# Attention in a transformer block: from one head at a time to four heads at a time, walked by key tiles

## The chip, the cores and the metric

The kernel runs on the 8 cores of one Trainium2 chip. Each core does the same program on its own data; the time is that of the slowest core, in microseconds (us), and lower is better. A core has TensorE (PE, matrix products into PSUM banks), VectorE (DVE), ScalarE (ACT), GpSimd (POOL) and SyncE (SP), which here only issues transfers (DMA). The engines run their own streams of instructions, each in the written order, and meet at semaphores: an instruction that waits holds up everything behind it on its engine.

## The reference, cut to what matters

```python
mod = silu(c) @ ada_w.T + ada_b            # six vectors: shift, scale, gate, twice
h = modulate(layernorm(x), shift_msa, scale_msa)
q, k, v = split_heads(h @ qkv_w.T + qkv_b) # 16 heads of 32
attn = softmax(where(mask, q @ k.T * 32**-0.5, -1e9))
x = x + gate_msa * ((attn @ v) @ proj_w.T + proj_b)
h = modulate(layernorm(x), shift_mlp, scale_mlp)
x = x + gate_mlp * (gelu(h @ fc1_w.T + fc1_b) @ fc2_w.T + fc2_b)
```

x is 4 x 1024 x 512 in float32. Two cores share a batch row: each has 512 queries of its own (`OWN`) and sees all 1024 keys.

## The kernel before

**Precision.** Products of x with weights, and scores, use operands split into a high and a low part (`_hi`, `_lo`), so that each product is three matmuls. The 16 heads are 4 groups of 4 (`G`, `HG`); a group's 128 columns of q and k come from three "pieces" of 12 matmuls each (`piece(g, c)`: c = 0 queries, 1 and 2 the two halves of the keys).

**Stacks.** Scores need the three terms stacked on 96 partitions: q_hi, q_hi, q_lo against k_hi, k_lo, k_hi, one stack for each head (`q_st`, `k_st`, two buffers each, by group). SP copies them there with 6 transfers a head from SBUF to SBUF (`stack_q`, `stack_k`). Rows 96 to 98 hold the mask and minus the row maximum, so that one matmul gives the shifted score.

**Maxima.** For each head PE computes the scores by queries (`query_scores`, 4 tiles of 128 queries x 1024 keys into `s_tile`), DVE takes the maxima (`maximum`), splits them into high and low (`split_maxima`, in SBUF), PE turns them into rows (`turn_maxima`), DVE copies those (`turn_out`) and SP puts them into the stack (`load_max_rows`). This runs two heads ahead (`LEAD = 2`).

**Attention by head.** For head i and each of 8 key tiles, `key_scores` gives a 128 keys x 512 queries tile in one of two `st_bank`s; ACT takes its exponential into `probs`; `weigh` multiplies four key tiles with `v_tok`, four products side by side in 32-column strips of `pv_bank`, and `copy_partial` (ACT) saves the sum. POOL adds up the probabilities (`sum_p`) for the denominators. After each group, `denominators` and `join_partials` (PE) reduce the sums, the inverse goes through DRAM (`SPREAD_AT`), `divide` (DVE) finishes `attn`.

**What sets the order.** The order of every engine is written out: between a head's 8 key tiles PE gets the next maxima (`SCORE_SLOTS`), the next pieces (`FILL`, `FILL_SLOTS`), and in heads 14 and 15 the output projection, one product in a slot (`PROJECT_SLOTS`). The first groups' pieces and the first two heads' maxima run ahead of the first head, between the value tiles (`value_tile`). After the last head come `tail_denominators` and `tail_ones`, DVE's `invert_late`, the projection of the last group, the second layernorm and the MLP, which this change doesn't touch.

## Time and profile before

| what | before |
|---|---|
| time, median of 3 runs | 334.4 us (333.38 to 334.65) |
| time of the profiled execution | 332.71 us |
| its span on the slowest core | 330.5 us (all cores 328.3 to 330.5) |
| PE / DVE / POOL / ACT busy | 298.7 / 221.9 / 200.6 / 156.8 us |
| chain that ended last | PE 72%, DVE 17%, DMA 4% |

The span runs from the first to the last instruction on the core; what lies around it is 2.2 us. A PE that is shown busy is not at its peak, since the ends of matmuls are modelled; the spacing of their starts is what counts. All times below are from the start of the span.

### The profile page before, as it was taken

To read this page: it belongs to the slowest core of one execution; us is meant where nothing else is said; L and a number is where in the kernel's file an instruction comes from. 1 tells how busy PE (TensorE), PEld (TensorE's weight loads), DVE (VectorE), ACT (ScalarE), POOL (GpSimd) and SP (SyncE) were. 2 spreads that over 40 slices of the span, in tenths; PEclk is the share of its full clock that TensorE was granted. 3 is DMA by queue.
4 is the path that set the end of the run, shared out by engine and by line. 5 is a ranking of instruction groups with operands and counts; after the bars stand their busy time and mean duration, and the time that the engine had idled before them with its cause. 6 is when DMAs were issued, how large, how long until landed. Compare 5 with 4: busy or idle time off the path is not lost.

```text
span 330.5 us, 3944 instructions; the slowest of 8 cores (328.3 to 330.5 us)
## 1 busy us (share of the span) xinstructions
PE 298.7 (90%) x1367; PEld 189.5 (57%) x1367; DVE 221.9 (67%) x301; ACT 156.8 (47%) x285; POOL 200.6 (61%) x119
## 2 busy tenths in 40 slices
PE   2368899989699899899998999999799999999995
PEld 2226787855346453555444433432388888888884
DVE  4869866987877978788678868905645971502524
ACT  1646806436556476466476768663537403204000
POOL 5335247707847686989799979999002994420600
PEclk9997999999989999999999999999999999999999
DMA  5997697603621092115233740026200303000002
GB/s 105 270 309 259 156 279 172 191 2 78 152 65 66 14 244 73 26 33 136 67 87 133 251 162 2 0 79 192 111 1 3 127 0 129 0 0 0 2 32 95
DMA packets 12677, 33.90 MB, mean 103 GB/s; under 512 B 3529, under 2 KB 4065, under 8 KB 11375
## 3 DMA queue, kind: packets, MB, share of 16 engines
q1 hardware_dynamic: 12658, 33.65, 35.5%
q8 instruction: 11, 0.18, 0.2%
q14 instruction: 8, 0.07, 0.1%
HBM read 22.98 MB, written 1.09 MB: 73 GB/s over the span
## 4 chain that ended last, share of the span: by engine, by line
PE 72%; DVE 17%; DMA 4%; ACT 2%; SPq 2%; issue 2%; DVEq 0%
PE s_tile L1341 13%; PE st_bank L1127 8%; PE s_tile L1112 8%; PE pv_bank L1140 7%; PE fill_bank L1077 7%; DVE neg_max L802 6%; PE st_bank L1334 5%; DMA wqk_raw<-in_wqk 4%; PE s_tile L1215 4%; PE s_tile L1334 3%; PE fill_bank L1334 2%; PE pv_bank L1334 2%; DVE max_cols L806 2%; PE pv_bank L1095 2%; PE fill_bank L1193 2%
## 5 line engine op out<-in xcount | busy, mean ns | idle before, releaser
L638 ACT ACTIVATE probs<-st_bank 128x512 f32<-128x512 f32 x128 | 72.2, 600 | 55.9 <-PE st_bank L1127 54.6
L802 DVE TENSOR_REDUCE neg_max<-s_tile 128x1 f32<-128x1024 f32 x64 | 76.1, 1214 | 9.2 <-PE s_tile L1112 9.2
L468 POOL TENSOR_TENSOR w_lo<-raw,w_hi 128x512 fp32r<-128x512 f32 x32 | 42.8, 1370 | 49.1 <-DVE w_hi L907 49.1
L1127 PE MATMUL st_bank<-q_st,k_st 99*128 99x512 f32 x128 | 53.8, 464 | 0.3 <-ACT probs L638 0.3
L476 POOL TENSOR_TENSOR sum_p<-probs 128x1024 f32<-128x1024 f32 x15 | 36.2, 2413 | 28.2 <-ACT probs L638 28.1
L1112 PE MATMUL s_tile<-k_st,q_st 97*128 97x512 f32 x128 | 42.0, 413 | 3.7 <-DVE neg_max L802 2.8
L1127 PEld LDWEIGHTS st_bank<-q_st,k_st 99*128 99x128 f32 x128 | 23.9, 189 | 34.8 <-ACT probs L638 22.9
L482 POOL TENSOR_TENSOR sum_p<-sum_p,probs 128x1024 f32<-128x1024 f32 x15 | 36.8, 2454 | 1.2
L479 POOL TENSOR_TENSOR sum_p<-sum_p,probs 128x1024 f32<-128x1024 f32 x15 | 36.2, 2416 | 1.9 <-ACT probs L638 0.9
L1140 PE MATMUL pv_bank<-probs,v_tok 128*32 128x512 f32 x256 | 35.6, 615 | 0.5
L1112 PEld LDWEIGHTS s_tile<-k_st,q_st 97*128 97x128 f32 x128 | 22.8, 191 | 10.8 <-DVE neg_max L802 4.9
L1341 PE MATMUL s_tile<-w_hi,u_lo 128*128 128x512 f32 x64 | 24.9, 389 | 0.0
L1341 PE MATMUL s_tile<-w_hi,u_hi 128*128 128x512 f32 x64 | 24.9, 389 | 0.0
L1341 PE MATMUL s_tile<-w_lo,u_hi 128*128 128x512 f32 x64 | 24.9, 389 | 0.0
L907 DVE CAST w_hi<-raw 128x512 fp32r<-128x512 f32 x20 | 21.3, 1128 | 0.0
L444 POOL TENSOR_TENSOR ada_buf<-ada_buf,silu_bc 128x512 f32<-128x512 f32 x11 | 14.8, 1378 | 10.1 <-DMA ada_buf<-in_ada 10.1
L698 ACT ACTIVATE u_hi<-st_bank,fc_bias 128x512 fp32r<-128x512 f32 x6 | 4.1, 691 | 29.2 <-PE st_bank L1334 29.2
L1023 DVE TENSOR_TENSOR u_lo<-st_bank,u_hi 128x512 fp32r<-128x512 f32 x6 | 4.0, 686 | 19.5 <-ACT st_bank L699 19.5
L1215 PE MATMUL s_tile<-w_proj,attn 128*128 128x512 f32 x32 | 15.8, 601 | 0.4 <-DVE attn L963 0.4
L814 DVE COPY max_rows<-s_tile 8x128 f32<-8x128 f32 x16 | 4.4, 278 | 15.7 <-PE s_tile L1118 15.7
L806 DVE CAST max_cols<-neg_max 128x4 fp32r<-128x4 f32 x16 | 14.6, 912 | 0.6
L1077 PE MATMUL fill_bank<-h_hi,wqk_hi 128*128 128x512 f32 x36 | 14.9, 414 | 0.0
(217 smaller groups left out, 578.9 us busy)
## 6 DMA issues: line engine op xcount, KB each, us to landing
raw<-in_wfc SPq DMA_DIRECT2D x8, 1024.0 KB, 5.2
ada_buf<-in_ada SPq DMA_DIRECT2D x8, 512.0 KB, 10.5
k_st<-k_hi SPq DMA_DIRECT2D x32, 128.0 KB, 2.4
wqk_raw<-in_wqk SPq DMA_DIRECT2D x4, 512.0 KB, 6.6
q_st<-q_hi SPq DMA_DIRECT2D x32, 64.0 KB, 2.0
k_st<-k_lo SPq DMA_DIRECT2D x16, 128.0 KB, 2.3
x_own<-in_x SPq DMA_DIRECT2D x2, 512.0 KB, 7.5
x_rest<-in_x SPq DMA_DIRECT2D x2, 512.0 KB, 15.2
```

The lines of the kernel that those rows point to most:

```text
L468: nc.gpsimd.tensor_tensor(lo[:, cols], raw[:, cols], hi[:, cols].bitcast(F32), ALU.subtract).then_inc(mlp_lo_ready, 1)
L476: nc.gpsimd.tensor_tensor(even_odd, probs[:, i % 2, 0:2, :], probs[:, i % 2, 2:4, :], ALU.add).then_inc(first_added, 1)
L479: nc.gpsimd.tensor_tensor(even_odd, even_odd, probs[:, i % 2, 4:6, :], ALU.add).then_inc(second_added, 1)
L482: nc.gpsimd.tensor_tensor(even_odd, even_odd, probs[:, i % 2, 6:8, :], ALU.add).then_inc(parts_summed, 1)
L638: nc.scalar.activation(probs[:, i % 2, kt, :], st_bank[kt % 2][:, :], ACT.Exp).then_inc(exp_done, 1)
L802: nc.vector.tensor_reduce(neg_max[:, i, qt:qt + 1], s_tile[qt % 2][:, :], AX_X, ALU.max, negate=True).then_inc(max_ready, 1)
L1077: last = nc.tensor.matmul(piece_place(g, c), w, h, start=n == 0, stop=n == len(products) - 1)
L1112: last = nc.tensor.matmul(s_tile[qt % 2][:, half * N:(half + 1) * N], q_st[buf][0:MAX_ROW, h, qt * P:(qt + 1) * P], k_st[buf][0:MAX_ROW, h ...
L1127: nc.tensor.matmul(st_bank[kt % 2][:, :], k_st[buf][0:ROWS, h, kt * P:(kt + 1) * P], q_st[buf][0:ROWS, h, :], start=True, stop=True).then_ ...
L1140: last = nc.tensor.matmul(pv_bank[j * HD:(j + 1) * HD, :], v_tok[:, kt, i * HD:(i + 1) * HD], probs[:, i % 2, kt, :], start=quad == 0, sto ...
L1334: last = nc.tensor.matmul(bank, w[c % 2][:, j, k, :], h[:, k, :], start=k == 0 and n == 0, stop=k == KT - 1 and n == TERMS - 1)
L1341: last = nc.tensor.matmul(big_banks[t], u[:, c % 2, j, t * P:(t + 1) * P], w[c % 2][:, j, :], start=c == 0 and j == 0 and n == 0, stop=c = ...
```

## The change

Attention now goes through a group's four heads together, key tile by key tile: a "slot" s is one (key tile, head) pair, s = 4 kt + h, 32 slots a group (`SLOTS`). The probabilities of four heads of one key tile are a slab; `probs` holds 4 slabs (`SLABS`). `weigh` takes the four heads of a slab into the four strips of `pv_bank`, which so gather the group's whole result: the partial sums and their joins are gone. POOL adds slabs, two heads at a time (`slab_added`); the last slab (the last three in the last group, `SUMMED`) goes straight from `probs` into the denominators on PE (`ones_product`). All 16 maxima of a group are turned at once (`TURN_SLOT`), and split into high and low as they leave PSUM (`turn_out`). Group 0's maxima run ahead of its first slot; group g+1's run in group g's slots 6 to 25 (`QUERY_SLOTS`), and the pieces of group g+2 in `PIECE_SLOTS`. Stacks of groups 1 to 3 are written to DRAM as a whole and read back, three transfers for each half of the keys and three for the queries.

```diff
+SLABS = 4
+SLOTS = TT * HG
+PIECE_SLOTS = {first + n: (c, 2 * n, 2) for c, first in ((1, 0), (2, 8), (0, 18)) for n in range(6)}
+QUERY_SLOTS = (6, 8, 9, 10, 11, 12, 13, 14, 16, 17, 18, 20, 21, 22, 24, 25)
+TURN_SLOT = 27
+DENOMINATORS_AT = (None, 1, 1, 2)
+SUMMED = (TT - 1, TT - 1, TT - 1, TT - 3)
+PROJECT_STEPS = {0: [(0, 0), (0, 1)], 1: [(0, 2), (0, 3)], 2: [(1, 0), (1, 1)], 3: [(1, 2), (1, 3)], 5: [(2, 0)], 6: [(2, 1)]}
+RESIDUAL_STEPS = {4: 0, 7: 1}
+ONES_STEPS = {6: TT - 3, 7: TT - 2}
...
+            def store_keys(g, half):
...
+                sp.dma_start(k_dram[g - 1, half, 0], k_hi[:, cols].bitcast(F32)).then_inc(keys_stored[half], 16)
+                sp.wait_ge(k_lo_ready, 2 * g + half + 1)
+                sp.dma_start(k_dram[g - 1, half, 1], k_lo[:, cols].bitcast(F32)).then_inc(keys_stored[half], 16)
...
+            def stack_keys(g, half):
+
+                if g >= 2:
+                    sp.wait_ge(st_full, SLOTS * (g - 2) + SLOTS // 2 * (half + 1))
+                sp.wait_ge(keys_stored[half], 32 * g)
+                for part, low in ((0, 0), (2, 0), (1, 1)):
+                    sp.dma_start(k_st[g % 2][part * HD:(part + 1) * HD, :, half * N:(half + 1) * N].bitcast(F32),
+                                 k_dram[g - 1, half, low].rearrange("(h p) s -> p h s", p=HD)).then_inc(keys_stacked[half], 16)
...
+            def load_max_rows(g):
+
+                sp.wait_ge(rows_ready, g + 1)
+                for row in range(2):
+                    sp.dma_start(q_st[g % 2][MAX_ROW + row:MAX_ROW + row + 1, :, :].bitcast(F32).rearrange("r h (t j) -> r (h t) j", j=P),
+                                 max_rows[:, row, :]).then_inc(rows_loaded, 16)
...
+            store_keys(1, 0)
+            stack_keys(1, 0)
+            load_max_rows(0)
+            store_keys(1, 1)
+            store_queries(1)
...
+            for g in range(G):
+                if g + 1 < G:
+                    stack_keys(g + 1, 1)
+                    stack_queries(g + 1)
...
                     sp.wait_ge(piece_full, 3 * G)
-                    load_raw(0)
                     sp.dma_start(w_proj[:, :, :], wproj).then_inc(wproj_loaded, 16)
...
+                    load_raw(0)
+                if g + 1 < G:
+                    load_max_rows(g + 1)
+                if g + 2 < G:
+                    store_queries(g + 2)
...
+                        nc.gpsimd.tensor_tensor(sum_p[:, heads, :], before, probs[:, (TT * g + kt) % SLABS, heads, :], ALU.add).then_inc(slab_added, 1)
...
+                    nc.scalar.activation(probs[:, (TT * g + kt) % SLABS, h, :], st_bank[s % 2][:, :], ACT.Exp).then_inc(exp_done, 1)
+                    if s == 0 and g == 0:
+                        queries_high(1)
...
+                    if s == 6 and g + 2 < G:
+                        keys_high(g + 2, 1)
...
-                nc.vector.tensor_copy(max_rows[:, i % 2, :], s_tile[1][0:2 * QT, 0:P]).then_inc(rows_ready, 1)
+                turned_maxima = s_tile[1][0:HG * QT, 0:P]
+                nc.vector.tensor_copy(max_rows[:, 0, :].bitcast(F32R), turned_maxima).then_inc(max_hi_ready, 1)
+                dve.wait_ge(max_hi_ready, g + 1)
+                nc.vector.tensor_tensor(max_rows[:, 1, :], turned_maxima, max_rows[:, 0, :], ALU.subtract).then_inc(rows_ready, 1)
...
+            for g in range(G):
+                if g == 0:
+                    queries_full(1)
+                    queries_split(1)
+                    late_modulation()
+                if g == 2:
+                    divide(0)
+                    gate_weights()
+                if g + 2 < G:
+                    keys_low(g + 2, 1)
+                    wqk_low(g + 2, 0)
+                if g + 1 < G:
+                    for m in range(HG * QT):
+                        maximum(g + 1, m)
...
+            for g in range(G):
+                for s in range(SLOTS):
+                    kt, h = divmod(s, HG)
+                    key_scores(g, s)
+                    if g + 2 < G and s in PIECE_SLOTS:
+                        fill(g + 2, s)
+                    if g + 1 < G and s in QUERY_SLOTS:
+                        query_scores(g + 1, QUERY_SLOTS.index(s))
+                    if h == 1 and TT * g + kt >= 1:
+                        weigh(TT * g + kt - 1)
+                        if kt == DENOMINATORS_AT[g]:
+                            denominators(g - 1)
+                        if g == G - 1:
+                            for piece_of in PROJECT_STEPS.get(kt, ()):
+                                project(*piece_of)
+                            if kt in RESIDUAL_STEPS:
+                                add_residual(RESIDUAL_STEPS[kt])
...
+                    if s == TURN_SLOT and g + 1 < G:
+                        turn_maxima(g + 1)
```

**Where the instructions stand.** First place: PE at the end of a unit of attention. Before, this is the border between heads 11 and 12; L1118 turns the maxima of head 13, L1112 are the scores for the first maximum of head 14, L1127 are key tiles of head 11 and, from the row that waits for the loaded rows, of head 12, L1140 is `weigh`.

```order
L1127 MATMUL st_bank<-q_st,k_st 128x512 [waits exp_done] x2
L1140 MATMUL pv_bank<-probs,v_tok 32x512 [waits partial_ready,exp_done]
L1140 MATMUL pv_bank<-probs,v_tok 32x512 x3
L1127 MATMUL st_bank<-q_st,k_st 128x512 [waits exp_done]
L1118 MATMUL s_tile<-ident,max_cols 8x128 [waits max_split,max_ready]
L1112 MATMUL s_tile<-k_st,q_st 128x512 [waits max_ready,stack_loaded2]
L1112 MATMUL s_tile<-k_st,q_st 128x512
L1127 MATMUL st_bank<-q_st,k_st 128x512 [waits exp_done,even_rows_loaded]
```

After, the same place is the border between groups 2 and 3: L1172 is the last maximum of group 3, L1181 turns all of them, L1195 are slots 26 to 31 of group 2 and then slot 0 of group 3, L1209 is `weigh`.

```order
L1172 MATMUL s_tile<-k_st,q_st 128x512 [waits max_ready]
L1172 MATMUL s_tile<-k_st,q_st 128x512
L1209 MATMUL pv_bank<-probs,v_tok 32x512 [waits exp_done]
L1209 MATMUL pv_bank<-probs,v_tok 32x512 x3
L1195 MATMUL st_bank<-q_st,k_st 128x512 [waits exp_done] x2
L1181 MATMUL s_tile<-ident,neg_max 16x128 [waits max_ready]
L1195 MATMUL st_bank<-q_st,k_st 128x512 [waits exp_done] x2
L1209 MATMUL pv_bank<-probs,v_tok 32x512 [waits exp_done]
L1209 MATMUL pv_bank<-probs,v_tok 32x512 x3
L1195 MATMUL st_bank<-q_st,k_st 128x512 [waits exp_done] x2
L1195 MATMUL st_bank<-q_st,k_st 128x512 [waits exp_done,rows_loaded]
```

Between the turn and the first key tile that needs its rows there was a whole head; now there are four key tiles and one `weigh`.

Second place: SP behind it. Before, the rows of heads 12 and 13 (L320) stand between transfers like this (L355 is an MLP weight, L409 the projection's weight, `den` and `inv` the denominators through DRAM):

```order
L320 DMA q_st<-max_rows 2x4x128 [waits rows_ready]
L400 DMA inv_dram<-den_cols 128x16 [waits cols_inverted]
L403 DMA den_inv<-inv_dram 32x512 [waits inv_stored]
L403 DMA den_inv<-inv_dram 32x512 x3
L409 DMA w_proj<-in_wproj 128x2048
L320 DMA q_st<-max_rows 2x4x128 [waits rows_ready]
L355 DMA raw<-in_wfc 128x2048
```

After, at the border between groups 1 and 2 (L350 are the rows of group 2, L445 the projection's weight, L412 an MLP weight, L325 the stores of group 3's queries, L335 and L343 the stacks of group 3):

```order
L363 DMA inv_dram<-den_cols 128x16 [waits cols_inverted]
L366 DMA den_inv<-inv_dram 32x512 [waits inv_stored]
L366 DMA den_inv<-inv_dram 32x512 x3
L445 DMA w_proj<-in_wproj 128x2048 [waits piece_full]
L412 DMA raw<-in_wfc 128x2048
L350 DMA q_st<-max_rows 1x16x128 [waits rows_ready]
L350 DMA q_st<-max_rows 1x16x128
L325 DMA q_dram<-q_hi 128x512 [waits q_late_hi_ready]
L327 DMA q_dram<-q_lo 128x512 [waits q_lo_ready]
L335 DMA k_st<-k_dram 32x4x512 [waits keys_stored1,st_full]
L335 DMA k_st<-k_dram 32x4x512 x2
L343 DMA q_st<-q_dram 32x4x512 [waits queries_stored,st_full]
```

The rows that the next slot 0 waits for have moved behind two transfers of 1 MB.

Third place: PE in the last group. Before, head 15 (L1215 is `project`, L1267 `add_residual`):

```order
L1127 MATMUL st_bank<-q_st,k_st 128x512 [waits exp_done]
L1215 MATMUL s_tile<-w_proj,attn 128x512 [waits attn_ready,wproj_gated]
L1127 MATMUL st_bank<-q_st,k_st 128x512 [waits exp_done]
L1267 MATMUL s_tile<-x_own,ident 128x512 [waits residual_ready]
L1127 MATMUL st_bank<-q_st,k_st 128x512 [waits exp_done]
```

After, group 3, key tiles 2 and 3 (L1252 is `project`, L1223 the denominators of group 2):

```order
L1195 MATMUL st_bank<-q_st,k_st 128x512 [waits exp_done] x4
L1209 MATMUL pv_bank<-probs,v_tok 32x512 [waits exp_done]
L1209 MATMUL pv_bank<-probs,v_tok 32x512 x3
L1223 MATMUL fill_bank<-probs,ones 32x512 [waits exp_done,den_copied]
L1223 MATMUL fill_bank<-probs,ones 32x512 x3
L1223 MATMUL fill_bank<-sum_p,ones 32x512 [waits slab_added]
L1223 MATMUL fill_bank<-sum_p,ones 32x512 x3
L1252 MATMUL s_tile<-w_proj,attn 128x512 [waits attn_ready,wproj_gated] x2
L1195 MATMUL st_bank<-q_st,k_st 128x512 [waits exp_done] x4
```

Where a key tile and a product took turns, four key tiles now stand in a row, and then all the other work of a slab.

## Rows read from the trace of the kernel before

**Rows 1.** The page, part 1: busy time, share of the span and instructions.

```profile
PE 298.7 (90%) x1367; PEld 189.5 (57%) x1367; DVE 221.9 (67%) x301; ACT 156.8 (47%) x285; POOL 200.6 (61%) x119
```

**Rows 2.** The page's costliest groups: busy us, mean ns, idle before and releaser.

```profile
L802 DVE TENSOR_REDUCE neg_max<-s_tile 128x1 f32<-128x1024 f32 x64 | 76.1, 1214 | 9.2 <-PE s_tile L1112 9.2
...
L482 POOL TENSOR_TENSOR sum_p<-sum_p,probs 128x1024 f32<-128x1024 f32 x15 | 36.8, 2454 | 1.2
...
L806 DVE CAST max_cols<-neg_max 128x4 fp32r<-128x4 f32 x16 | 14.6, 912 | 0.6
```

**Rows 3.** Timeline, start and length: first key tile, and the last denominators on DVE.

```profile
71.43 0.63 PE L1127 MATMUL st_bank<-q_st,k_st 99*128 99x512 f32 x2
...
225.71 0.72 DVE L882 STREAM_TRANSPOSE den_inv<-st_bank 128x512 f32<-128x512 f32 x1 [10.91 <-PE st_bank L1181]
```

**Rows 4.** The chain that ended last, in order of time: start, us, what.

```profile
46.94 2.72 PE fill_bank L1095 x12
...
71.05 0.70 ACT k_hi L559
71.77 0.75 DVE k_lo L792
...
98.06 0.99 PE pv_bank L1140 x8
...
99.95 0.69 PE fill_bank L1077 x3
100.75 0.47 PE s_tile L1112 x2
...
144.52 0.47 PE st_bank L1127 x2
...
162.67 1.85 PE fill_bank L1193 x16
```

**Rows 5.** Timeline: maxima without POOL's adds, and one head's turn into rows.

```profile
64.94 2.34 DVE L802 TENSOR_REDUCE neg_max<-s_tile 128x1 f32<-128x1024 f32 x2
...
184.27 0.27 PE L1118 MATMUL s_tile<-ident,max_cols 128*8 128x128 f32 x1 [0.20 <-DVE max_cols L808]
...
184.58 0.28 DVE L814 COPY max_rows<-s_tile 8x128 f32<-8x128 f32 x1 [0.45 <-PE s_tile L1118]
...
185.14 2.35 DVE L802 TENSOR_REDUCE neg_max<-s_tile 128x1 f32<-128x1024 f32 x2 [0.28 <-PE s_tile L1112]
```

**Rows 6.** Timeline: one key tile on PE and its exponential on ACT.

```profile
194.31 0.50 PE L1127 MATMUL st_bank<-q_st,k_st 99*128 99x512 f32 x1
...
194.84 0.60 ACT L638 ACTIVATE probs<-st_bank 128x512 f32<-128x512 f32 x1 [0.52 <-PE st_bank L1127]
```

**Rows 7.** SP's timeline: a store to DRAM and the load that waits for it.

```profile
133.51 0.57 SPq L394 DMA_DIRECT2D den_dram<-den_inv  x1
135.24 0.33 SPq L396 DMA_DIRECT2D den_cols<-den_dram  x1
```

**Rows 8.** DMA issues: count, KB each, median us from issue to landing.

```profile
raw<-in_wfc SPq DMA_DIRECT2D x8, 1024.0 KB, 5.2
...
fc_bias<-in_fc_b SPq DMA_DIRECT2D x1, 8.0 KB, 17.8
```

**Rows 9.** Windows: length, busy by engine, granted clock, DMA share, GB/s.

```profile
88.00:90.00 2.00, 0.17 (x2) 0.16 (x2) 1.65 (x2) 0.60 (x1) 1.92 (x2) 1.00 0.92 209
90.00:92.00 2.00, 2.00 (x7) 1.41 (x6) 1.52 (x3) 0.82 (x2) 1.91 (x1) 0.61 0.91 207
```

**Rows 10.** DVE's groups with two inputs in SBUF, as in rows 2.

```profile
L952 DVE TENSOR_TENSOR w_proj<-w_proj,gates 128x512 f32<-128x512 f32 x4 | 10.0, 2552 | 0.0
...
L866 DVE TENSOR_TENSOR wqk_lo<-wqk_raw,wqk_hi 128x512 fp32r<-128x512 f32 x4 | 6.4, 1610 | 0.0
```

**Rows 11.** Timeline: two neighbouring projection products in head 14.

```profile
205.45 1.02 PE L1215 MATMUL s_tile<-w_proj,attn 128*128 128x512 f32 x2
...
206.54 1.02 PE L1215 MATMUL s_tile<-w_proj,attn 128*128 128x512 f32 x2
```

794 lines of the change are left out of this document (374 added, 420 removed).

## The prediction

> **What bounds the kernel now.** The page first: PE is busy for 90% of the span, DVE for 67%, POOL for 61% [rows 1], so PE looks like the bound. But the price rows of the chain say otherwise for attention: a maximum's two score matmuls start 0.47 us apart from the next work, a key tile takes 0.235, three piece products 0.69, a `weigh` of four products 0.99 [rows 4]. A head without pieces is 8 x 0.235 + 4 x 0.47 + 2 x 0.99 = 5.7 us of PE, and attention from the first key tile at 71.4 to the last denominators at 225.7 [rows 3] takes 154.3 us for 16 heads, 9.6 each. What fills the rest is the loop through DVE. Its groups show it: 64 maxima at 1.21 us, and 16 splits of a 128 x 4 tile at 0.91 us each, though the same engine copies an 8 x 128 row tile out of PSUM in 0.28 [rows 2, 5]. So the reader sees two engines that take turns, PE and DVE, with POOL making one small DVE operation long. The question is what the change does to these turns, so I follow the time of four events: T0, T1, T2, T3, the first key tile of each group, and D, when the last denominators reach DVE. Behind D nothing changes, so the new time is the old one plus D - 225.7.
>
> **What is taken away.** DVE loses 16 splits and 16 row copies, 16 x (0.91 + 0.28 + 0.28) = 23.5 us (the split's subtraction counted like the copy, at most 0.28), and gets 4 x 2 operations like the copy from PSUM, 2.2 us. ACT loses 16 copies of partial sums, PE the joins. POOL's adds are 44 instead of 45 at 2.45 us [rows 2]: no change. All of it is worth something only where DVE or ACT is waited for, and the waits move.
>
> **Start, T0.** Value tiles 4 and 5 now run before the first maximum: the one before them ends at 49.66, each takes 2.72 [rows 4], so the first scores start at 55.1 and DVE 0.7 later (0.47 and the 0.2 to 0.28 that a waiting engine needs [rows 4, 5]). All 16 maxima of group 0 now come first: 16 x 1.17 [rows 5], one `keys_low` of 0.75 [rows 4] and 4 value sums, counted the same: 22.5 us, to 78.3. PE has 16 x 0.47 + 40 x 0.23 = 16.7 us in that time, so DVE sets it. On SP, `load_max_rows(0)` stands behind `stack_keys(1, 0)`, which waits until k_lo of group 1 (DVE's last operation but one, 77.1) is stored in DRAM: a store and the load behind it are 1.73 us apart [rows 7], so 78.8; five issues at 0.57 follow, the last starts at 81.1. It lands after some 1.7 like the store, at 82.8; behind the 768 KB before it, at the 209 GB/s that stacks of 32 partitions ran at [rows 9], 3.7 us long, at 84.2. I take T0 = 83.5. Before, it was 71.4, but with 8 of 64 maxima done, not 16.
>
> **Group 0, to T1.** The queries of group 1 go through a long round: the first exponential (0.54 + 0.60 [rows 6]), then q_hi and q_lo, some 0.7 each (priced by the k rows [rows 4]) = T0 + 2.5; PE waits for it with its first piece product. Then slots 0 to 5: 12 products 2.8, keys 1.2, `weigh` 0.99, so key tile 6 at T0 + 7.6. Stores and loads: store at T0 + 3.1 (0.6 for the issue ahead), landed at 4.8, six issues, the last landing at 8.4 if nothing queues, at 12 if 1.5 MB moves at 209 GB/s. DVE is not ready earlier anyway: after key tile 6 come its exponential, `keys_high` 0.70, `keys_low` 0.75 and `wqk_low` 1.61 [rows 10], that is 0.54 + 0.60 + 0.70 + 0.75 + 1.61 = 4.2, first maximum at T0 + 11.8. Then 16 x 1.21 + 2 x 0.75 = 20.9 on DVE; PE's share of slots 6 to 25 is 20 x 0.235 + 16 x 0.47 + 12 x 0.23 + 5 x 0.99 = 19.9, so DVE leads by little. Then the border: 0.2 wait, 0.31 turn, twice 0.28 for the two PSUM operations [rows 5], 0.57 for the first row, 1.73 for the second [rows 7]: 3.4 us, in which PE has only 4 key tiles and a `weigh` (2.4 at ACT's pace) and DVE nothing. T1 = 83.5 + 11.8 + 20.9 + 3.4 = 119.6.
>
> **Group 1, to T2.** Slots 0 to 5 carry pieces, two `weigh`s and the denominators of group 0 (1.85 [rows 4]): 6 x 0.69 + 2 x 0.99 + 1.85 = 8.0. The same 4.2, then 20.9 and an inversion of at most 0.3, then 3.4: T1 + 36.8 = 156.4. But here the rows stand on SP behind `w_proj` and `raw0`, 2 MB issued when the pieces are done (about 150). One MB lands in 5.2 us [rows 8], of which some 3.5 move data: the two are through by 159 or so. A load of 8 KB took 17.8 us at the start, issued behind megabytes [rows 8]. Bounds for the extra wait: 0 if the rows overtake, 4.5 if they queue to the end. I take 2.5: T2 = 158.9. The Trainium skill, page "DMA: Bandwidth & Descriptors", section "Queues, rings and completion order", says that each DMA engine consumes one issuer's descriptors in ring order; the 17.8 us agree, and by that rule the wait is 4.5 and the sum 2.0 us higher.
>
> **Group 2, to T3.** No pieces: slots 0 to 5 go at ACT's pace, 6 x 0.6 and one copy, then `weigh` and denominators, 7.0; 0.8 to the first maximum; 16 x 1.21 + 0.3 = 19.7; border 3.4. T3 = 158.9 + 30.9 = 189.8. `gate_weights` now stands before these maxima on DVE, 4 x 2.55 [rows 10]; it starts when `w_proj` is there and ends by about 166.5, just when the maxima could begin: hidden, at a price of up to 4 if `w_proj` is late.
>
> **Group 3, to D.** There are no maxima left, and the other work of each slab stands in one block after slot h = 1. Sum of PE: 32 keys 7.5, 8 `weigh`s 7.9, 10 projection products and 2 residuals at 0.86 (neighbours start 1.09 apart with a key tile between [rows 11]) 10.3, denominators and ones 3.7, behind the last key 3: 32.5 us if all overlaps, as heads 14 and 15 do. But with two banks, keys 2 and 3 of a slab are issued at the end of a block, key 0 of the next waits for the exponential of key 2 (0.54 + 0.60), key 1 for the next one (0.60 later) [rows 6]: 2.1 us from block to block, in which PE has 0.94 of work, and 2.7 where ACT also copies weights. Blocks 21.9, seven gaps 17.4, first keys 0.5, last denominators 2.8: 42.6. I take 40, near the serial end, since the written order leaves PE nothing else: D = 229.8.
>
> **The sum.** D - 225.7 = +4.1; with +0.5 for half clock: after a window with 0.17 us of PE work in 2 the granted clock read 0.61 in 90 to 92, most of it at 1.2 GHz instead of 2.4 [rows 9], and T0 and T2 have pauses of 2 to 4 us, mostly in front of work that waits anyway. That is 332.7 + 4.6 = 337.3 for an execution like the profiled one. The profiled one lies 0.5% under the median of 334.4; in the terms of the median it is 339.0. **I predict 339 us, slower by 1.4%.**
>
> **Rivals.** (a) *Slower still, chance 0.17:* the stacks move at 209 GB/s and hold up every border, the rows queue for the whole 4.5, and the clock is low after each pause. +1.5 at T0 and slot 6, +2 at T2, +2.5 of clock: 343 to 346. It speaks for it that 12 transfers of before filled the DMA engines to 0.92 [rows 9]; against it, that slots 0 to 5 give 7 us of cover. To it belongs `gate_weights`: the Trainium skill, page "SBUF — State Buffer", section "Who interferes with whom", says that a DVE operation with two inputs in SBUF is blocked by a POOL operation that reads there; 2.55 us [rows 10] agree, and POOL still adds slabs there.
> (b) *No change, chance 0.18:* the round trips are at their short ends: T0 -0.9, no queue at T2 -2.5, no low clock -0.5: 333 to 336.
> (c) *Faster, chance 0.25:* the last group runs at PE's own sum. If the slabs of group 3 take 4.1 us each instead of 5.0, D is 7.5 earlier and the time 331.5; together with one short round trip 329. For it speaks that DVE's 21 us are really gone and heads 14 and 15 had no gaps; against it the two banks. It decides at 4.2 us a slab: below that the kernel is faster.
> My case holds the remaining 0.40, with 336 to 343 as its own range.
>
> **Range and chances.** About 0.5% (1.7 us) is what a measurement of this kernel can tell from no change. From 330, a little into (c), to 346, the end of (a). Faster 0.25, same 0.18, slower 0.57 (0.40 + 0.17).
>
> **What would show it.** After: first key tile at 83 to 84; group starts some 36, 39 and 31 us apart; PE idle before slot 0 of each group, released by a DMA of rows; eight blocks in the last group with gaps of about 2 us, each ended by ACT; `max_rows` operations on DVE at 0.3 us. I am wrong if T0 comes before 80, if DVE's maxima run on through a border without a gap of some 10 us, or if the last group takes under 36 us.

## The result, and the profile after

The changed kernel takes **363.1 us** (median of 4 runs, 359.9 to 369.6) against 334.5 us before: the ratio is **1.0765, 95% interval 1.071 to 1.082**. The prediction was 339 us, slower by 1.4%, with a range of 330 to 346. The direction was right, the size far off. The profiled execution took 360.38 us, its slowest core a span of 358.6 (all cores 347.8 to 358.6, much wider apart than before's 328.3 to 330.5).

In some executions, whatever the kernel, the cores of a die show a lower granted clock; ratios leave those out (here 359.9 and 360.4 us are left), and where too few others were left for a ratio, the table below gives means over the undisturbed cores alone.

The page of the kernel after, part 1; it answers to [rows 1].

```profile
PE 307.7 (86%) x1325; PEld 191.9 (54%) x1325; DVE 198.3 (55%) x255; ACT 148.7 (41%) x269; POOL 194.0 (54%) x119
```

DVE lost 23.6 us, a little more than the 21.3 forecast. PE gained 9 us with 42 instructions fewer, the first hint that its clock fell. The costliest group of DVE on the page of after, answering to [rows 2]; the splits of `max_cols` are gone:

```profile
L859 DVE TENSOR_REDUCE neg_max<-s_tile 128x1 f32<-128x1024 f32 x64 | 75.9, 1220 | 29.2 <-PE s_tile L1172 29.2
```

The maxima cost what they did, but DVE now waits 29.2 us for PE's scores ahead of them, where it waited 9.2. The time that DVE was freed of, it waits. The timeline of after on the slowest core shows the events that the prediction follows (start, length, what; in brackets the wait and what ended it). Lines 1, 3, 6 and 7 are the first key tiles T0 to T3 of the groups, lines 2 and 4 the scores for the next group's first maximum, line 8 is D. It answers to [rows 3].

```profile
83.58 0.80 PE L1195 MATMUL st_bank<-q_st,k_st 99*128 99x512 f32 x1 [3.64 <-DMA q_st<-max_rows]
...
97.42 1.22 PE L1172 MATMUL s_tile<-k_st,q_st 97*128 97x512 f32 x2 [3.98 <-DMA q_st<-q_dram]
...
129.12 0.50 PE L1195 MATMUL st_bank<-q_st,k_st 99*128 99x512 f32 x1 [0.86 <-DMA q_st<-max_rows]
...
139.75 0.74 PE L1172 MATMUL s_tile<-k_st,q_st 97*128 97x512 f32 x2 [1.33 <-DMA q_st<-q_dram]
...
168.06 1.17 SPq L350 DMA_DIRECT2D q_st<-max_rows  x2
...
175.79 1.22 PE L1195 MATMUL st_bank<-q_st,k_st 99*128 99x512 f32 x2 [6.02 <-DMA q_st<-max_rows]
...
211.55 0.89 PE L1195 MATMUL st_bank<-q_st,k_st 99*128 99x512 f32 x2 [0.54 <-ACT probs L699]
...
254.51 0.72 DVE L932 STREAM_TRANSPOSE den_inv<-fill_bank 128x512 f32<-128x512 f32 x1 [21.85 <-PE fill_bank L1223]
```

D moved from 225.71 to 254.51, by 28.8; the profiled time by 27.7. So the whole loss lies ahead of D, as assumed. Windows of after on the same core (length, busy us and instructions of PE, PEld, DVE, ACT, POOL, then granted clock, DMA share, GB/s): the stretch behind the wait at 97, the 16 maxima of group 1, those of group 2, the border to group 2 in two pieces, the 16 maxima of group 3.

```profile
97.40:104.00 6.60, 6.58 (x21) 4.29 (x21) 3.08 (x3) 1.68 (x3) 4.03 (x2) 0.56 0.32 88
97.40:125.60 28.20, 27.36 (x117) 16.45 (x117) 20.40 (x18) 13.26 (x24) 22.46 (x10) 0.90 0.24 68
139.70:167.10 27.40, 26.46 (x117) 15.51 (x117) 21.84 (x21) 13.21 (x24) 23.48 (x12) 0.94 0.30 94
168.00:174.00 6.00, 1.77 (x11) 0.45 (x10) 6.00 (x3) 1.85 (x4) 6.00 (x5) 0.79 0.99 341
174.00:190.00 16.00, 13.95 (x57) 4.61 (x57) 8.37 (x8) 6.32 (x12) 6.17 (x5) 0.65 0.47 121
186.30:207.70 21.40, 20.79 (x94) 9.45 (x94) 18.94 (x17) 13.52 (x25) 21.40 (x10) 1.00 0.16 51
```

In the second and third window PE is busy for all but 0.8 to 0.9 us and DVE for 0.72 and 0.80 of it only: PE sets the pace where the prediction said DVE. The first shows 21 matmuls in 6.6 us at a clock of 0.56, most of it at 1.2 GHz. The windows of the pieces' line alone tell why PE leads:

```profile
97.40:125.60 28.20, 8.40 (x24) 5.13 (x24) 0.90 0.24 68
139.70:167.10 27.40, 8.36 (x24) 4.96 (x24) 0.94 0.30 94
```

There are 24 piece products in these slots. The prediction's sum has 12.

A block of the last group in the timeline of after: `weigh`, two projection products, the last two key tiles, and the exponential for which PE must wait next.

```profile
229.22 1.07 PE L1209 MATMUL pv_bank<-probs,v_tok 128*32 128x512 f32 x8
...
230.22 1.98 PE L1252 MATMUL s_tile<-w_proj,attn 128*128 128x512 f32 x4
...
231.64 1.04 PE L1195 MATMUL st_bank<-q_st,k_st 99*128 99x512 f32 x2
...
232.48 0.60 ACT L699 ACTIVATE probs<-st_bank 128x512 f32<-128x512 f32 x1 [2.28 <-PE st_bank L1195]
```

ACT had nothing for 2.28 us while PE did the block, and then PE waits for ACT: they take turns, as forecast.

**Stages of every kernel**, in us, means over cores: T0, the lengths of groups 0 to 3 (from first key tile to first key tile, the last one to D), D, and the ratio of the whole time to before.

| kernel | T0 | group 0 | 1 | 2 | 3 | D | time / before |
|---|---|---|---|---|---|---|---|
| before | 70.9 | 39.4 | 38.2 | 35.1 | 40.8 | 224.5 | 1 |
| after | 83.0 | 43.5 | 44.7 | 35.1 | 43.0 | 249.3 | 1.0765 (1.071 to 1.082) |
| E1 rows first (cores 1, 6, 7) | 83.1 | 42.7 | 40.8 | 40.3 | 43.0 | 249.9 | |
| E2 early queries (4, 5) | 82.3 | 41.4 | 43.5 | 34.9 | 43.0 | 245.1 | |
| E3 spread (4 to 7) | 83.0 | 44.0 | 44.3 | 35.5 | 71.4 | 278.3 | |
| E4 warm (0, 1, 4 to 7) | 82.7 | 41.9 | 45.8 | 32.9 | 43.0 | 246.2 | |
| E5 one a slot (2, 3, 6, 7) | 82.9 | 44.7 | 44.7 | 35.2 | 36.0 | 243.6 | |
| E6 late loads | 83.0 | 42.8 | 40.2 | 36.9 | 36.0 | 238.9 | 1.0485 (1.038 to 1.059) |
| E7 fewer pieces | 82.8 | 41.2 | 48.3 | 34.9 | 43.0 | 250.2 | 1.0813 (1.069 to 1.094) |
| E8 pieces first | 82.3 | 40.7 | 44.4 | 35.2 | 43.0 | 245.5 | 1.0656 (1.056 to 1.075) |
| E9 split alone | 71.1 | 37.6 | 38.7 | 33.8 | 40.6 | 221.7 | 0.9909 (0.988 to 0.994) |
| E10 all, cold | 79.3 | 41.8 | 40.4 | 36.5 | 36.0 | 234.1 | 1.0323 (1.027 to 1.038) |
| E11 all, warm | 80.2 | 39.8 | 41.4 | 35.1 | 36.0 | 232.5 | 1.0244 (1.019 to 1.029) |

On average D is 24.8 us later: 12.1 by T0, 12.7 by the four groups. The cores of one execution lie apart, in after by 4.9 us at T0 and by 4.1 in group 0 (41.4 to 45.5); where a row is a mean over two or three cores, differences under some 2 us in these columns say little.

### The profile page after: what moved, and what is told of

It reads as the page before. It is cut to its first block, busy times and chain, and to the rows that moved or that the text cites. A ratio compares the mean times of both kernels' runs of the same rounds, so it can differ in the third digit from the quotient of the medians.

```text
span 358.6 us, 3690 instructions; the slowest of 8 cores (347.8 to 358.6 us)
## 1 busy us (share of the span) xinstructions
PE 307.7 (86%) x1325; PEld 191.9 (54%) x1325; DVE 198.3 (55%) x255; ACT 148.7 (41%) x269; POOL 194.0 (54%) x119
## 3 DMA queue, kind: packets, MB, share of 16 engines
q1 hardware_dynamic: 15778, 38.37, 36.5%
## 4 chain that ended last, share of the span: by engine, by line
PE 63%; DMA 13%; DVE 10%; issue 5%; ACT 4%; SPq 3%; POOL 1%; DVEq 0%; ACTq 0%
PE s_tile L1376 12%; PE st_bank L1195 8%; PE pv_bank L1209 7%; DVE neg_max L859 6%; PE s_tile L1172 6%; PE st_bank L1369 5%; DMA q_st<-q_dram 4%; DMA wqk_raw<-in_wqk 4%; PE fill_bank L1128 3%; PE s_tile L1128 3%; PE s_tile L1369 3%; DMA q_st<-max_rows 3%; PE s_tile L1252 3%; PE fill_bank L1223 2%; PE fill_bank L1369 2%
## 5 line engine op out<-in xcount | busy, mean ns | idle before, releaser
L859 DVE TENSOR_REDUCE neg_max<-s_tile 128x1 f32<-128x1024 f32 x64 | 75.9, 1220 | 29.2 <-PE s_tile L1172 29.2
L524 POOL TENSOR_TENSOR sum_p<-sum_p,probs 128x1024 f32<-128x1024 f32 x36 | 85.0, 2397 | 6.4 <-ACT probs L699 6.4
L1195 PE MATMUL st_bank<-q_st,k_st 99*128 99x512 f32 x128 | 59.2, 491 | 17.2 <-DMA q_st<-max_rows 10.5
L1195 PEld LDWEIGHTS st_bank<-q_st,k_st 99*128 99x128 f32 x128 | 24.9, 201 | 58.1 <-ACT probs L699 29.2
L1172 PE MATMUL s_tile<-k_st,q_st 97*128 97x512 f32 x128 | 43.8, 424 | 7.7 <-DMA q_st<-q_dram 5.3
L524 POOL TENSOR_TENSOR sum_p<-probs 128x1024 f32<-128x1024 f32 x8 | 18.9, 2367 | 48.3 <-PE fill_bank L1223 20.6
L1209 PE MATMUL pv_bank<-probs,v_tok 128*32 128x512 f32 x256 | 35.8, 633 | 0.1
L1172 PEld LDWEIGHTS s_tile<-k_st,q_st 97*128 97x128 f32 x128 | 23.8, 198 | 17.7 <-DMA q_st<-q_dram 5.9
L957 DVE CAST w_hi<-raw 128x512 fp32r<-128x512 f32 x20 | 21.3, 1129 | 0.0
L476 POOL TENSOR_TENSOR wqk_lo<-wqk_raw,wqk_hi 128x512 fp32r<-128x512 f32 x5 | 6.5, 1325 | 22.1 <-ACT wqk_hi L590 22.1
L756 ACT ACTIVATE u_hi<-st_bank,fc_bias 128x512 fp32r<-128x512 f32 x6 | 4.1, 690 | 29.2 <-PE st_bank L1369 29.2
L944 DVE TENSOR_TENSOR attn<-attn,den_inv 128x512 f32<-128x512 f32 x3 | 15.4, 5120 | 1.0 <-DMA den_inv<-inv_dram 1.0
L1252 PE MATMUL s_tile<-w_proj,attn 128*128 128x512 f32 x32 | 15.6, 615 | 0.0
L1128 PE MATMUL fill_bank<-h_hi,wqk_lo 128*128 128x512 f32 x28 | 12.6, 451 | 2.1 <-DVE q_lo L839 1.9
L1376 PEld LDWEIGHTS s_tile<-w_hi,u_hi 128*128 128x128 f32 x64 | 12.0, 188 | 2.5
## 6 DMA issues: line engine op xcount, KB each, us to landing
ada_buf<-in_ada SPq DMA_DIRECT2D x8, 512.0 KB, 10.9
```

Of the source, the lines that this page charges most:

```text
L524: nc.gpsimd.tensor_tensor(sum_p[:, heads, :], before, probs[:, (TT * g + kt) % SLABS, heads, :], ALU.add).then_inc(slab_added, 1)
L859: nc.vector.tensor_reduce(neg_max[:, HG * g + h, qt:qt + 1], s_tile[(m + 1) % 2][:, :], AX_X, ALU.max, negate=True).then_inc(max_ready, 1)
L957: nc.vector.tensor_copy(hi[:, cols], raw[:, cols]).then_inc(mlp_hi_ready, 1)
L1128: last = nc.tensor.matmul(piece_place(g, c), w, h, start=n == 0, stop=n == len(products) - 1)
L1172: last = nc.tensor.matmul(s_tile[(m + 1) % 2][:, half * N:(half + 1) * N], q_st[buf][0:MAX_ROW, h, qt * P:(qt + 1) * P], k_st[buf][0:MAX_R ...
L1195: nc.tensor.matmul(st_bank[n % 2][:, :], k_st[buf][0:ROWS, h, kt * P:(kt + 1) * P], q_st[buf][0:ROWS, h, :], start=True, stop=True).then_i ...
```

## Experiments

The theory after the result: the loss is a later start, a PE that is fuller than counted, at half clock behind each pause, a queue on SP at T2, and a last group whose engines take turns. The rivals are that one of these carries nearly all of it, or that the taking of turns, the queue or the clock only fill time that something else would take. E1 to E5 are edits of after, each on one suspect.

**E1, rows ahead of the two 1 MB loads.**

```diff
                 if g == 1:
+                    load_max_rows(g + 1)
+                    store_queries(g + 2)
                     sp.wait_ge(piece_full, 3 * G)
                     sp.dma_start(w_proj[:, :, :], wproj).then_inc(wproj_loaded, 16)
-                    load_raw(0)
...
                     stack_queries(g + 1)
+                if g == 2:
+                    load_raw(0)
```

> SP issues the maxima's rows of group 2 and the two stores of group 3's queries ahead of the projection's weight, and the first MLP weight (1 MB) behind group 3's stacks. Queue theory: the rows no longer lie behind 2 MB; the border between groups 1 and 2, 7.7 us from the issue of the rows to the first key tile, becomes 2.5 to 3 like the border behind it (2.9), so T2 comes about 5 us earlier, and with a shorter pause of TensorE less of the half clock from 174 to 190 (0.65 granted) is paid: 5 to 9 us off the time. Rival, VectorE: divide(0), which took 8.43 us and ended at 177, and the gating of the weight behind it hold the first maximum of the next group at 180 or later whatever TensorE does: T2 is 5 earlier, but T3 no more than 5 and perhaps 0 to 3. Rival, the rows' own latency: T2 unchanged.

Group 1 is 3.9 shorter and group 2 is 5.2 longer; D didn't move, and neither did the fastest execution (359.5 us against 359.9). Timeline of E1, core 6: slot 0 of group 2, and the scores for the next maximum (lines 3 higher than in after):

```profile
169.05 0.73 PE L1198 MATMUL st_bank<-q_st,k_st 99*128 99x512 f32 x2 [2.82 <-DMA q_st<-max_rows]
...
181.98 0.73 PE L1175 MATMUL s_tile<-k_st,q_st 97*128 97x512 f32 x2 [3.37 <-DMA q_st<-q_dram]
```

And its window between the two:

```profile
169.00:182.00 13.00, 9.32 (x40) 2.67 (x40) 6.99 (x5) 4.25 (x8) 6.28 (x4) 0.74 1.00 268
```

The rows no longer wait 6.0 us, but the megabytes now stand ahead of the stacks of group 3 (DMA share 1.00), and the first maximum comes 13.6 after T2 instead of 9.9. The queue is real, and moving it by one place only moves the wait.

**E2, the queries of group 1 split ahead of the first exponential**, on ACT:

```diff
+            queries_high(1)
             for g in range(G):
...
-                    if s == 0 and g == 0:
-                        queries_high(1)
```

> ScalarE makes q_hi of group 1 ahead of the first exponential instead of behind it. Latency theory: ScalarE stands idle from 78.3 to 84.4, and the full queries are ready at 80.7; q_hi, q_lo and their stores come 4 us earlier, the stacks land at 93.5 instead of 97.3, and the wait of 3.98 us before the first maximum of group 1 goes, with the half clock behind it (0.56 from 97.4 to 104, 2.9 us): 4 to 7 us off. It also takes away the 1.9 us in which TensorE waits for q_lo. Rival, bandwidth: from 77.6 to 97.3 some 3.3 MB of stores and stacks are moved at about 200 GB/s, DMA share 0.78 to 0.80, so the stacks land no more than 1 to 2 us earlier: 0 to 2 off.

From T0 to the first maximum of group 1 it takes 10.9 instead of 13.1 (12.1 on the quickest core of after). So the round trip through DRAM in front of slot 6 is on the path, but the gain is nearer to the bandwidth rival than to the 4 to 7 us of the latency theory. What group 0 gains as a whole is not settled: its 41.4 is a mean over two cores, and two cores of after took 41.4 as well.

**E3, the last group's other work one product a slot**, each head's value product, ones product and projection product behind its own key tile:

```diff
+                weigh_head(TT * g + kt - 1, h)
...
+                if s in PROJECT_SLOTS:
+                    project(*PROJECT_SLOTS[s])
```

> In the last group the value products, the denominators' products and the projection stand one to three in each slot instead of in one block behind the second slot of a slab; the same instructions. Serial theory: the last group's 43.0 us are the chain block, two key tiles, two exponentials, with gaps of 2.3 to 2.6 us on ScalarE; spread, a slot costs the longer of ScalarE (0.60, some 25 us with the copies) and TensorE (0.49, or 1.35 where a projection product stands, 28 to 32 in all): D - T3 falls to 29 to 33 and the time by 10 to 14. Rival, GpSimd or the early copies: the sums over slabs (six adds of 2.4 us in a row from 229.8 to 244.2) and ScalarE's eight weight copies set the pace, and the last group keeps 40 or more.

It went the other way by 28 us on every core, all of it in group 3. Timeline of E3, one slot:

```profile
207.77 0.50 PE L1195 MATMUL st_bank<-q_st,k_st 99*128 99x512 f32 x1
...
208.20 1.04 PE L1219 MATMUL pv_bank<-probs,v_tok 128*32 128x512 f32 x2
...
209.17 1.13 PE L1290 MATMUL s_tile<-w_proj,attn 128*128 128x512 f32 x2
```

A `weigh_head` is one product (shown x2; a whole `weigh` of four is shown x8), and the next work starts 0.97 behind it. In after a whole `weigh` takes 1.00 (229.22 to 230.22). The four heads' products, which write four strips of the bank, run together when they stand side by side and one after the other when something stands between them. On core 4 the group's value products keep PE busy for 33.5 us, where they took 9.6 in after. So E3 didn't test the taking of turns; E5 does.

**E4, dummy products in front of the waits** that keep PE at work, before slot 0 (4, 1 and 7 of them in groups 0 to 2) and before the first maxima (4 and 1):

```diff
+            def warm_up(products):
+                for _ in range(products):
+                    nc.tensor.matmul(big_banks[1], ident[:, :], mask_q[:, :], start=True, stop=True)
...
                 if s == 0:
+                    warm_up({0: 4, 1: 1, 2: 7}.get(g, 0))
                     pe.wait_ge(rows_loaded, 32 * (g + 1))
```

> Products that nobody reads fill TensorE's five waits: 4 before group 0's first key tile and 4 before the first maximum of group 1, 1 and 1 in group 1, 7 before group 2's first key tile, 0.86 us each at full clock; added work only. Clock theory: the granted clock no longer falls to 0.5 behind the waits (84 to 104, 142 to 145, 175 to 185 in the kernel as changed), which frees 2.9 us behind the first maximum of group 1, 1.8 in group 1 and 4 to 5 in group 2: 7 to 9 off the time. Rival: the work at half clock lies beside transfers and ScalarE that are waited for anyway, and only 0 to 2 come off; or the products themselves are too long and it is slower.

Windows of E4, core 6, behind the two long waits:

```profile
96.50:104.00 7.50, 7.50 (x35) 5.20 (x35) 5.27 (x5) 3.13 (x6) 5.49 (x3) 1.00 0.30 100
173.20:180.30 7.10, 6.54 (x39) 2.12 (x39) 1.05 (x2) 3.64 (x7) 0.20 (x1) 1.00 0.78 184
```

The clock stays at 1.00 where it was 0.56 to 0.65. From T2 to the next maximum it takes 7.7 instead of 9.9, group 0's maxima 25.6 instead of 26.9; the border to group 2, with the queue in it, is 1.9 longer, and on three of the six cores it is the dummies (6.2 us) that PE does there to the end. D gains 3.1, or 2.6 against the same six cores of after: much less than the 7 to 9 of the clock theory. What the clock gives and what the dummies cost is not told apart here.

**E5, the last group's projection, residual and ones products one a slot, the `weigh` kept whole** (the projection starts in slot 7, and the denominators of group 2 go to slots 2 and 6):

```diff
-                        if g == G - 1:
-                            for piece_of in PROJECT_STEPS.get(kt, ()):
-                                project(*piece_of)
...
+PROJECT_SLOTS = {7: (0, 0), 8: (0, 1), 10: (0, 2), 12: (0, 3), 14: (1, 0), 15: (1, 1), 16: (1, 2), 18: (1, 3), 20: (2, 0), 22: (2, 1)}
...
+                    if g == G - 1:
+                        last_group(s)
```

> In the last group the four value products of a slab stay together behind its second slot, since apart they cost 1.0 us each and together 1.0; each projection product, residual and set of four denominators' products stands behind a slot of its own. Serial theory: the last group, 43.0 us on every core of the kernel as changed, falls to TensorE's sum, 32 to 37, and the time by 6 to 11. Rival: ScalarE's weight copies and GpSimd's slab sums set the pace, 41 to 43 stay.

Group 3 takes 36.0 instead of 43.0, on every core alike. Timeline of E5, two slots of the last group:

```profile
216.23 1.02 PE L1271 MATMUL s_tile<-w_proj,attn 128*128 128x512 f32 x2
216.43 0.60 ACT L699 ACTIVATE probs<-st_bank 128x512 f32<-128x512 f32 x1 [0.31 <-PE st_bank L1196]
...
216.69 1.03 PE L1196 MATMUL st_bank<-q_st,k_st 99*128 99x512 f32 x2
...
217.56 1.02 PE L1271 MATMUL s_tile<-w_proj,attn 128*128 128x512 f32 x2
```

ACT's wait is 0.31 where it was 2.28. The taking of turns cost 7.0 us, and its cause is the written order of PE.

**E6, E5 and both 1 MB loads behind the stacks of group 3**, `gate_weights` behind the last turn:

```diff
-                    sp.dma_start(w_proj[:, :, :], wproj).then_inc(wproj_loaded, 16)
-                    load_raw(0)
...
+                if g == 2:
+                    sp.wait_ge(piece_full, 3 * G)
+                    sp.dma_start(w_proj[:, :, :], wproj).then_inc(wproj_loaded, 16)
+                    load_raw(0)
```

> The one before, and the two loads of 1 MB go behind the last stacks on SP, the gating of the projection's weight behind the maxima of the last group. Queue theory: the rows of group 2 no longer lie behind the loads (6.7 us from issue to key tile in the mean of the cores becomes 2.9), and the last stacks no longer either: group 1 takes 4 us less than 44.7, group 2 stays at 35 or falls by 2 (half clock): 4 to 6 off the kernel before it. Rival: the loads only meet another transfer or hold up the first projection: 0, as where the rows alone went ahead (group 1 3.9 shorter, group 2 5.2 longer).

From SP's issue of the rows to T2 it is now 3.1 us instead of 6.7, group 1 is 4.5 shorter, and of that 1.7 comes back in group 2. D is 4.7 ahead of E5's, and the ratio to before falls from after's 1.0765 to 1.0485.

**E7, fewer pieces**: the last two groups' pieces for c = 0 and 2 do one of their three products, so their low parts are left out of the computation.

```diff
                 products = list(piece_products(g, c))
+                if g >= 2 and c != 1:
+                    products = products[1::TERMS]
```

> Leaves out 16 of the 36 piece products of each of groups 2 and 3 (those with a low part, of the queries and of the second half of the keys); all the others, and all of VectorE's work, stay. If TensorE sets the pace in the slots with maxima (my sum counted 12 products there where there are 24): the 26.9 us from the first maximum to the last in groups 0 and 1 fall by up to 16 x 0.235 = 3.8 to 23, and the time by 6 to 8. If VectorE sets it, as the prediction had it: no change there, 0 to 1 off the time.

The stretches of 16 maxima shrink from 26.9 to 24.5 and from 27.0 to 25.9, though 16 products at 0.23 are 3.7 each. Behind that the gain is lost and more: group 1 takes 48.3. Timeline of E7, core 0:

```profile
126.03 0.77 PE L1131 MATMUL fill_bank<-h_hi,wqk_lo 128*128 128x512 f32 x1 [1.72 <-DVE wqk_lo L916]
```

and its windows behind it:

```profile
124.00:128.00 4.00, 2.28 (x6) 1.50 (x5) 2.08 (x2) 0.91 (x2) 1.33 (x1) 0.60 0.90 201
128.00:132.00 4.00, 4.00 (x15) 1.61 (x14) 0.00 (x0) 1.15 (x3) 0.00 (x0) 0.54 0.92 217
```

PE reaches the border earlier, waits there for a weight's low part from DVE, and then does the first slots of the group at a clock of 0.54 to 0.60: the first maximum comes 12.6 after T1 instead of 10.0, and from the issue of the rows to T2 it takes 8.8 instead of 6.7. The time, which was to fall by 6 to 8 us if PE sets the pace, can't be told from after's.

**E8, group 1's pieces ahead of the last value tiles at the start**, so that its queries and keys are split and stored before T0 (it holds E2's edit, and SP stacks the second half of the keys ahead of the rows of group 0):

```diff
-                    if unit < 2:
-                        value_tile(QT + 2 + unit, n, here)
+                    if unit >= 3:
+                        value_tile(QT + 2 + unit - 3, n, here)
                     else:
-                        c = (1, 2, 0)[unit - 2]
+                        c = (1, 2, 0)[unit]
```

> Group 1's pieces come ahead of value tiles 6 and 7 between the first maxima, its stores and stacks 5 to 10 us earlier, its q_hi ahead of the first exponential; the rows of group 0 stand ahead of the query stacks on SP. Round-trip theory: the 13.1 us from the first key tile to the first maximum of group 1 are the trip through DRAM and fall to 6 to 8, what slots 0 to 5 cost; group 0 takes 36 to 38 instead of 43.5; 5 to 7 off. Rival: the stacks now lie ahead of the rows and the first key tile comes 2 to 4 later, or VectorE's splits and the weights' low part hold the first maximum: 0 to 3 off.

From T0 to the first maximum it takes 7.4 instead of 13.1. But the 16 maxima then take 29.7 instead of 26.9. Timeline of E8, core 2:

```profile
91.25 2.37 POOL L526 TENSOR_TENSOR sum_p<-probs 128x1024 f32<-128x1024 f32 x1 [0.58 <-ACT probs L702]
91.39 2.78 DVE L922 TENSOR_TENSOR wqk_lo<-wqk_raw,wqk_hi 128x512 fp32r<-128x512 f32 x1
...
95.36 0.81 PE L1178 MATMUL s_tile<-k_st,q_st 97*128 97x512 f32 x2 [1.92 <-DVE neg_max L860]
```

DVE's `wqk_lo`, now ahead of a maximum, starts just behind a POOL add and takes 2.78 us; PE waits 1.92 for the maximum behind it, and from 96 to 100 the granted clock of this core reads 0.50 and 0.68. Core 6 of the same execution shows what that costs. There `wqk_lo` falls between two POOL adds:

```profile
88.29 0.68 DVE L922 TENSOR_TENSOR wqk_lo<-wqk_raw,wqk_hi 128x512 fp32r<-128x512 f32 x1
```

PE doesn't wait behind it, the clock stays at 1.00, and the 16 maxima take 25.5 us, where the other seven cores took 29.0 to 30.6. Core 0 has the delay too, but the clock stays at 1.00 behind it, and it takes 29.0: 3.5 of the difference need no low clock. The ratio falls to 1.0656 only, and its interval overlaps after's.

**E9, the split from PSUM alone, in the kernel before**: still one head at a time, with one buffer for the rows instead of two and two row transfers a head instead of one.

```diff
-                nc.vector.tensor_copy(max_cols[:, i % 2, 0:QT].bitcast(F32R), neg_max[:, i, :]).then_inc(max_hi_ready, 1)
...
-                nc.vector.tensor_copy(max_rows[:, i % 2, :], s_tile[1][0:2 * QT, 0:P]).then_inc(rows_ready, 1)
+                nc.vector.tensor_copy(max_rows[:, 0, :].bitcast(F32R), s_tile[1][0:QT, 0:P]).then_inc(max_hi_ready, 1)
+                dve.wait_ge(max_hi_ready, i + 1)
+                nc.vector.tensor_tensor(max_rows[:, 1, :], s_tile[1][0:QT, 0:P], max_rows[:, 0, :], ALU.subtract).then_inc(rows_ready, 1)
...
-                nc.tensor.transpose(s_tile[1][0:2 * QT, 0:P], max_cols[:, i % 2, :], ident[:, :]).then_inc(turned, 1)
+                nc.tensor.transpose(s_tile[1][0:QT, 0:P], neg_max[:, i, :], ident[:, :]).then_inc(turned, 1)
```

> The kernel before with one part of the change alone: a head's four maxima are turned first and split from PSUM (two operations of 0.28 us) instead of split as a 128 x 4 tile (0.91 us in the mean, plus 0.16) and copied (0.28) after the turn; one buffer for the rows instead of two, and two row transfers a head instead of one. What the price rows say: VectorE's turn gets some 0.8 us a head shorter, and it is one of two engines that take turns: 14 heads x 0.3 to 0.8 = 4 to 10 us off, 1.2 to 3%. Rival: TensorE is the bound of attention (90% busy, 7 us of waits for VectorE in all, of which 3.1 at the turn): 0 to 3 off. Rival on the other side: the second row transfer holds up SP or the next head's rows, 1 to 5 slower.

330.55 us (median of 10 runs), ratio 0.9909 (0.988 to 0.994): a gain of 0.9%, small but clear of the noise, where 4 to 10 us were expected. It is the only version that beats both kernels. Groups of DVE and PE in E9:

```profile
L812 DVE CAST max_rows<-s_tile 4x128 fp32r<-4x128 f32 x16 | 4.4, 277 | 28.6 <-PE s_tile L1118 28.6
...
L1118 PE MATMUL s_tile<-ident,neg_max 128*4 128x128 f32 x16 | 4.4, 272 | 0.0
```

and the same two in the kernel before:

```profile
L814 DVE COPY max_rows<-s_tile 8x128 f32<-8x128 f32 x16 | 4.4, 278 | 15.7 <-PE s_tile L1118 15.7
...
L1118 PE MATMUL s_tile<-ident,max_cols 128*8 128x128 f32 x16 | 4.3, 271 | 3.1 <-DVE max_cols L808 3.1
```

DVE's busy time fell by 15.1 us (206.8 against [rows 1]). From T0 to D the kernel gained 3.0, about what PE had waited at its turns (3.1). At the turns PE no longer waits, and DVE waits for them 12.9 longer instead.

**E10 and E11, the repairs together**: E6 and E8, but the rows of group 0 ahead of the second key stack, and `wqk_low` of the later groups on POOL; E11 with dummy products on top (3, 1, 3, 1 before the groups, 1, 2, 3 before the maxima). E10's edit beyond those shown:

```diff
             load_max_rows(0)
...
             store_queries(1)
+            stack_keys(1, 1)
+            stack_queries(1)
...
+                    if kt == 2 and g + 2 < G:
+                        wqk_low(g + 2, (0,))
```

> The kernel as changed with the loads of 1 MB late, one product a slot in the last group, group 1's pieces first with the rows ahead of the second key stack, and the weights' low parts of groups 2 and 3 on GpSimd instead of VectorE. If the terms measured one by one add up: group 0 from 43.5 to 38 or 39, group 1 to 40, group 2 to 36, group 3 to 36, the first key tile at 79 to 81: last denominators at 229 to 233 in the mean of the cores, 249.3 before, which is a time of 340 to 346. Rival: what one border gives back the next takes, as in three of the runs so far: 350 or more.

> The same with products that nobody reads in TensorE's waits (3, 1, 3 and 1 ahead of the first key tiles, 1, 2 and 3 ahead of the first maxima). Clock theory: the granted clock stays at 1.00 behind the borders; group 0 36 to 37, group 1 39, group 2 33 to 34, group 3 36: last denominators at 223 to 227 in the mean, time 333 to 339, level with the kernel before. Rival: the products cost as much as the clock gives: same as without them.

1.0323 (1.027 to 1.038) and 1.0244 (1.019 to 1.029): repaired, the change still loses. E10 came as expected (343.1 us); E11, at 341.5, missed its 333 to 339, and the two intervals overlap. Windows of E11, core 5: 22 us of group 0, 27 of group 1, group 3, and, PE alone, all from T0 to D.

```profile
90.00:112.00 22.00, 21.90 (x105) 13.55 (x104) 17.34 (x15) 11.38 (x20) 20.59 (x10) 1.00 0.28 84
126.00:153.00 27.00, 26.43 (x128) 15.36 (x124) 19.11 (x18) 13.28 (x23) 23.85 (x12) 1.00 0.33 101
194.90:230.90 36.00, 35.01 (x173) 12.56 (x176) 8.79 (x9) 24.94 (x44) 30.43 (x17) 1.00 0.17 59
...
79.40:230.90 151.50, 143.90 (x680) 1.00 0.38 110
```

The window of before from T0 to D, PE alone:

```profile
71.40:225.70 154.30, 145.72 (x722) 0.99 0.33 92
```

And the dummies among PE's groups of E11 in that stretch:

```profile
L1159 PE MATMUL s_tile<-mask_q,ident 128*128 128x512 f32 x22 | 10.4, 592 | 0.0
```

Within the groups PE is at work nearly all the time at full clock. From T0 to D it has 143.9 - 10.4 = 133.5 us of the kernel's own work, 12.2 less than before, because the scores of eight maxima and one piece moved ahead of T0 and the joins are gone. But dummies and idle time, the waits at the borders, are 10.4 + 7.6 = 18.0 where before had 8.6 of idle time. So D - T0 is only 2.8 us shorter on these cores (1.3 in the means), and T0 is 9.3 later in the means: what moved ahead mostly came on top there.

## Why the prediction was right in direction and wrong in size

Its steps, with the forecast and what the slowest core showed, in us:

| step | forecast | measured |
|---|---|---|
| T0 | 83.5 | 83.6 |
| group 0: to the first maximum / 16 maxima / border | 11.8 / 20.9 / 3.4 | 13.8 / 28.1 / 3.6 |
| group 1: the same | 12.2 / 21.2 / 5.9 | 10.6 / 27.3 / 8.7 |
| group 2: the same | 7.8 / 19.7 / 3.4 | 10.6 / 21.3 / 3.9 |
| group 3, to D | 40 | 43.0 |
| D | 229.8 | 254.5 |

**The step that failed** is "PE's share of slots 6 to 25 is 20 x 0.235 + 16 x 0.47 + 12 x 0.23 + 5 x 0.99 = 19.9, so DVE leads by little." The terms 20.9 and 21.2 for 16 maxima rest on it, and they are short by 7.2 and 6.1, more than half of the 24.7 that D is off. PE leads in these slots, and not by little: at full clock the 16 maxima take 25.5 to 26.6 us (E4, E11). Three parts make up the 7.2 and 6.1, estimated from these runs.

The first is the count. `PIECE_SLOTS` puts two pieces of 12 products into these slots, and the windows show x24. With 24 the same prices give 22.7, which is 1.8 and 1.5 over the two terms.

The second is what stays at full clock, 2.8 and 3.8. Timeline of E11, core 5, group 0: the first score, the key tile of slot 26, the last maximum.

```profile
89.51 0.73 PE L1185 MATMUL s_tile<-k_st,q_st 97*128 97x512 f32 x2 [2.95 <-DMA q_st<-q_dram]
...
113.60 0.73 PE L1209 MATMUL st_bank<-q_st,k_st 99*128 99x512 f32 x2
...
113.81 1.22 DVE L863 TENSOR_REDUCE neg_max<-s_tile 128x1 f32<-128x1024 f32 x1
```

PE takes 24.1 us from the first line to the second. By the spacing of starts the 24 piece products (5.6) and the five `weigh`s (5.0) cost what was priced; the 32 scores cost 8.3 instead of 7.5 and the 19 key tiles 5.2 instead of 4.5. More than half of this excess stands beside a `weigh`: the last score ahead of one and the key tile behind it are 0.32 to 0.34 from the next start, not 0.235. The last 1.4 us, to 115.0, are DVE's: it adds the queries' bias (0.75) and takes the last maximum when PE is done with these slots. PE's sum ended without it.

The third part is the low clock, 2.6 and 0.8: 28.1 and 27.3 at a granted clock of 0.90 and 0.94, against 25.5 and 26.5. That PE has the lead E7 bears out in part: it took out 16 products, 3.7 us, and got back 2.3 and 1.1. In group 2, without pieces, the same term was 1.6 short.

**The half clock** was priced at 0.5 in all, from one window [rows 9]. E4 and E11 price it, less what the dummies cost: some 3 us of D in after, 1.6 in the repaired kernel. The pauses were forecast; that the stretch *behind* them is slow, and that it holds the work for the next border's wait, was not.

**The queue at T2** was taken as 2.5, with 4.5 as the bound. From the issue of the rows to the key tile it takes 7.7 on this core (168.06 to 175.79) and 6.7 in the mean, without the loads 3.1 (E6): a queue of 3.6 to 4.6. The Trainium skill, page "DMA: Bandwidth & Descriptors", section "Queues, rings and completion order", says that each DMA engine consumes one issuer's descriptors in ring order; the trace agrees, with rows issued at 168.06 behind two loads and a DMA share of 0.99 until 174. The bound was the better value.

**The first maxima** of groups 1 and 3 came 2.0 and 2.8 late; that of group 2 came 1.6 early, which hid part of the loss. E2 gets 2.2 of the first back with an earlier split, E4 2.2 of the second with the clock at 1.00.

**The last group**: the serial sum of 42.6 was right (43.0), and the choice of 40 below it was the error. That it is the written order, not a bound, E5 shows with 36.0. So rival (c), the last group at PE's own sum, was not there to be had in this order, and PE's own sum was about 35, not 32.5 (busy 35.0 of 36.0 us in E11's window).

**What held**: the start (T0 within 0.1, in part by luck: the last maximum ended at 76.7 instead of 78.3, and the rows, issued at 78.9 instead of some 80.5, then took 4.6 us to the key tile instead of 3.0); that DVE's saved time would mostly be lost; that next to nothing behind D changes (D moved by 28.8, the time by 27.7); PE's waits for rows before slot 0 of groups 0 to 2 (3.64, 0.86, 6.02; before group 3 the wait of 0.54 is ACT's); the two `max_rows` operations, 0.28 as priced. `gate_weights` was hidden. Its neighbour was not foreseen. In the timeline of after, DVE's first and third `divide` and POOL:

```profile
166.88 2.52 POOL L533 TENSOR_TENSOR x_own<-x_own,proj_bias 128x512 f32<-128x512 f32 x2
...
168.56 8.43 DVE L944 TENSOR_TENSOR attn<-attn,den_inv 128x512 f32<-128x512 f32 x1
...
169.35 4.65 POOL L524 TENSOR_TENSOR sum_p<-sum_p,probs 128x1024 f32<-128x1024 f32 x2
...
173.96 2.49 POOL L533 TENSOR_TENSOR x_own<-x_own,proj_bias 128x512 f32<-128x512 f32 x2
...
229.76 14.42 POOL L524 TENSOR_TENSOR sum_p<-sum_p,probs 128x1024 f32<-128x1024 f32 x6
...
231.03 1.63 DVE L944 TENSOR_TENSOR attn<-attn,den_inv 128x512 f32<-128x512 f32 x1
```

The same operation takes 8.43 us in the first place and 1.63 in the second, and 0.68 in E11 with POOL idle (199.29, core 5). POOL works without a gap in both places of after; in the first the `divide` ends 0.5 us behind the last of five POOL operations (176.45), in the second behind the first of six. The Trainium skill, page "SBUF — State Buffer", section "Who interferes with whom", says that a DVE instruction with two inputs in SBUF contends with a GpSimd instruction that reads SBUF, under an exclusive lock; the trace agrees, with 0.68 us beside an idle POOL against 1.63 and 8.43. Why one `divide` was held through five operations and the other through one is not shown. The first `divide` lay inside PE's wait for the rows here. E8 shows such an operation on the path.

Of the rivals, (a), slower still, came nearest, and its 343 to 346 was too low as well. The range missed because every case in it kept DVE's pace for the 16 maxima; the count of 12 alone would have moved it by 3.3 us only.

**Still open**: why starts beside a `weigh` come later, and why the cores of after lie 11 us apart (some of it comes at T0, 80.3 to 85.1, and at the border to group 2, 5.3 to 8.2 from the issue of the rows).

## What to carry to other kernels

Before valuing time taken off an engine, count the other engine's instructions in the same slots from the order itself, all of them: DVE was relieved of 15 us in E9 and the kernel gained the 3 that PE had waited for it. Working by groups gathers the waits into a few borders, where a transfer's round trip has no work beside it, and a single repair at one border is often given back behind it (E1, E7, E8). When two engines hand over through two buffers, write the order one piece of other work at a time (E5: 7 us), but keep together what runs together (E3: 28 us lost).

## What the runs showed of the hardware that was not expected

- Four products of 128 x 32 into four strips of one bank take 1.00 us together; with other products between them each takes about as long alone (0.97), and group 3 grew from 43.0 to 71.4 us (E3).
- One DVE operation with both inputs in SBUF was held through five POOL operations in a row: 8.43 us, against 1.63 behind a single one and 0.68 with POOL idle. In E8 the seven cores with such a delay of 2.1 us took 3.5 to 5.1 us longer for the 16 maxima than the one without.
- Behind waits of PE of 4.0 and 6.0 us the granted clock read 0.56 and 0.65 over the next 6.6 and 16 us; dummy products in the waits kept it at 1.00 (E4).
